# Four chained graph networks: the third network's scores as two one-pass products against stacked key halves, and two norms moved into the second network's last convolution

### What is the reference?

```python
h = relu(layernorm(x)); x = x + L0_gnn(h)          # 4 blocks of attention with 4 heads of 128
h = relu(layernorm(x)); x = x + L1_gnn(h)          # two Chebyshev convolutions: x @ W0 + prop(x) @ W1 + b
h = relu(layernorm(x)); x = x + L2_gnn(h)          # below
h = relu(layernorm(x)); x = x + L3_gnn(h)

# L2_gnn: C, HID, H = 512, 1024, 8;  D = C // H = 64
y = _layernorm(h, ln_att_g, ln_att_b)
q, k, v = (y @ Wq.T + bq, y @ Wk.T + bk, y @ Wv.T + bv)       # each 1250 x 8 heads x 64
scores = q . k / 8 + att_bias                                 # on the edges, per head
out = segment_softmax(scores) @ v
h = h + out @ Wo.T + bo
h = h + silu(_layernorm(h, ln_ff_g, ln_ff_b) @ W1.T + b1) @ W2.T + b2
```

### Which lines change?

Scores of the third network. Each key is split into a high and a low part, both float32r. For an even head the 64 rows of the high part stay and the 64 rows of the low part are copied by DMA into the other 64 partitions of the same tile, and for an odd head the other way round, so that a key tile has 128 rows: high and low of one head. Queries are doubled by DMA (the same 64 rows in both halves), and split by ScalarE and VectorE into high and low, for each row tile once. A score chunk is then the sum of two float32r products of 128 rows: high queries with the stacked keys, low queries with the stacked keys. The heads are taken in the order odd, then even. The odd heads' stacked keys lie where x was, so x goes to device memory and comes back during the last row tile.

Norms. The two norms between conv2 and qkv2 are taken in three batches of row tiles inside conv2, with the transposes of the first four tiles between its matmuls, and the rest inside qkv2.

```diff
@@ -42,6 +42,8 @@
 TURNS_LEFT = NT + 1 - LEAD
+HEAD_ORDER = [1, 3, 5, 7, 0, 2, 4, 6]
@@ -129,6 +131,7 @@
         KEYS = [[part(f"K_high_{c}", aW + 2 * KC * D + c * N, N) for c in range(KC)], T2P[1]]
@@ -289,10 +292,10 @@
         stage("conv2", w0_in=16, w1_in=16, w2_in=16, w3_in=16, hi_ready=2, w_ready=2, upd_done=NT, x_upd=NT)
-        norm_stage("pre2", "relu", transposed=False)
-        norm_stage("z1", "affine", in_parts=True, gb_in=32, cws_ready=1)
-        stage("qkv2", w2_in=16, hi_ready=1, w_ready=1, col_in=16, qbs_ready=1, grp_done=34, out_a=17, out_d=17)
-        att_stage("att2", BH, cws_ready=1, bia_in0=16 * NT, bia_in1=16 * NT)
+        stage("pre2", pre_stats=len(BATCHES), pre_std=len(BATCHES), pre_rstd=len(BATCHES), pre_rows=NT)
@@ -445,11 +448,6 @@
             load(WQ.raw, A["w2"][0], "w0_in")
-            t = at("conv2")
-            for i in range(NT):
-                wait(sp, S["x_upd"], t("x_upd"), i + 1)
-                load(xs_rows[i], X[:, i, :], "x_saved")
@@ -457,6 +455,16 @@
+            for a, b in BATCHES:
+                t = at("conv2")
+                for i in range(a, b):
+                    wait(sp, S["x_upd"], t("x_upd"), i + 1)
+                    load(xs_rows[i], X[:, i, :], "x_saved")
+                t = at("pre2")
+                for i in range(a, b):
+                    wait(sp, S["pre_rows"], t("pre_rows"), i + 1)
+                    load(x2_rows[i], X[:, i, :], "x2_saved")
+            load(WV.raw, A["w2"][2], "w2_in")
@@ -473,6 +481,8 @@
             load(CWR, A["later_rows"][1], "cwr_in")
+            wait(sp, S["s_done"], t("s_done"), BH * (NT - 1) + BH // 2)
+            load_tile(sp, X, x2_dram[:, :].rearrange("(t p) d -> p t d", p=P), "x_back")
             wait(sp, S["max_ready"], t("max_ready"), BH * NT)
@@ -567,6 +577,42 @@
+            def move_keys(k):
+
+                odd, j = STACK_ORDER[k]
+                a, n = CHUNKS[j]
+                to = 64 - 64 * odd
+                for c in range(KC):
+                    wait(gp, S["k_parts"], at("qkv2")("k_parts"), KC * k + c + 1)
+                    gp.dma_start(STACKED[odd][c][to:to + 64, a:a + n].bitcast(F32),
+                                 KEYS[1][c][64 * odd:64 * odd + 64, a:a + n].bitcast(F32)).then_inc(S[f"k_moved{odd}"], 16)
+
+            def double_queries(i):
+
+                if i >= 2:
+                    wait(gp, S["s_done"], at("att2")("s_done"), BH * (i - 1))
+                for half in range(2):
+                    for odd in range(2):
+                        gp.dma_start(T3[64 * half:64 * half + 64, :, 500 * (i % 2) + P * odd:500 * (i % 2) + P * odd + P],
+                                     T2[64 * odd:64 * odd + 64, :, i * P:(i + 1) * P]).then_inc(S[f"q_in{i % 2}"], 16)
+
+            for k in range(3):
+                move_keys(k)
+            gp.wait_ge(S["k_moved1"], 16 * KC * 2)
+            gp.wait_ge(S["k_moved0"], 16 * KC)
+            double_queries(0)
+            move_keys(3)
+            move_keys(4)
+            gp.wait_ge(S["k_moved1"], 16 * KC * 3)
+            gp.wait_ge(S["k_moved0"], 16 * KC * 2)
+            double_queries(1)
+            move_keys(5)
+            for i in range(2, NT):
+                double_queries(i)
+            for k in range(2):
+                gp.wait_ge(S[f"q_in{k}"], 64 * NT // 2)
+            gp.wait_ge(S["k_moved0"], 16 * KC * 3)
@@ -588,6 +634,22 @@
+            def stacked_parts(t, k):
+
+                odd, j = STACK_ORDER[k]
+                a, n = CHUNKS[j]
+                rows = slice(64 * odd, 64 * odd + 64)
+                for c in range(KC):
+                    wait(v, S["k_hi"], t("k_hi"), KC * k + c + 1)
+                    v.tensor_tensor(KEYS[1][c][rows, a:a + n], T3[rows, c, a:a + n], STACKED[odd][c][rows, a:a + n].bitcast(F32), ALU.subtract).then_inc(S["k_parts"], 1)
+
+            def double_parts(t, i):
+
+                a = 500 * (i % 2)
+                for c in range(KC):
+                    wait(v, S["q_hi"], t("q_hi"), KC * i + c + 1)
+                    v.tensor_tensor(KEYS[1][c][:, a:a + 250], T3[:, c, a:a + 250], KEYS[1][c][:, a + 250:a + 500].bitcast(F32), ALU.subtract).then_inc(S["q_parts"], 1)
@@ -756,9 +818,46 @@
-            def update(t, dst, add=True, split_after={}, residual=False, norm_at=None, turn=None):
+            def second_conv(t, t_pre, t_norm, turn):
+
+                def again(k):
+
+                    a, b = BATCHES[k]
+                    for i in range(a, b):
+                        wait(v, S["pre_rows"], t_pre("pre_rows"), i + 1)
+                        o = v.bn_stats(BN[:, i, :], X[:, i, :])
+                    step(o)
+                    statistics(t_norm, k, a, b)
 
                 for i in range(NT):
+                    wait(v, S["upd_done"], t("upd_done"), i + 1)
+                    v.tensor_tensor(X[:, i, :], X[:, i, :], bank(i % 4), ALU.add).then_inc(S["x_upd"], 1)
+                    wait(v, S["x_upd"], t("x_upd"), i + 1)
+                    o = v.bn_stats(BN[:, i, :], X[:, i, :])
+                    if i == 2:
+                        low_part(WK, t, 0)
+                    if i in (3, 7):
+                        step(o)
+                        statistics(t_pre, i // 4, *BATCHES[i // 4], done="pre_stats")
+                        scales(t_pre, i // 4, *BATCHES[i // 4], root="pre_std", done="pre_rstd")
+                        again(i // 4)
+                    if i in (4, 8):
+                        scales(t_norm, i // 4 - 1, *BATCHES[i // 4 - 1])
+                    for d in {4: [0, 1], 5: [2], 6: [3], 8: [4]}.get(i, []):
+                        turn(d)
+                    if i == 5:
+                        low_part(WQ, t, 1)
+                step(o)
+                statistics(t_pre, 2, *BATCHES[2], done="pre_stats")
+                turn(LEAD)
+                scales(t_pre, 2, *BATCHES[2], root="pre_std", done="pre_rstd")
+                again(2)
+
...
+                    if back and i == 0:
+                        v.wait_ge(S["x_back"], 32)
@@ -826,9 +925,15 @@
+                    if stack_keys is not None:
+                        for k in {1: [0], 3: [1], 5: [2, 3], 7: [4]}.get(i, []):
+                            stacked_parts(t, k)
...
+                if stack_keys is not None:
+                    stacked_parts(t, 5)
+                    double_parts(stack_keys, 0)
@@ -909,13 +1014,15 @@
+                    first = h == 0
+                    h = HEAD_ORDER[h] if third else h
@@ -957,6 +1064,8 @@
+                    if third and n % heads == 3 and n < steps - heads:
+                        double_parts(t, n // heads + 1)
@@ -1153,23 +1262,15 @@
-            update(at("conv2"), X, split_after={2: WK, 4: WQ})
...
-            norm(at("pre2"), X, "relu")
-            t = at("z1")
-            for i in range(NT):
-                wait(v, S["xn_ready"], t("xn_ready"), i + 1 - NT)
-                o = v.bn_stats(BN[:, i, :], X[:, i, :])
-            step(o)
-            turn = norm(t, X, "affine", in_parts=True)
-            qkv(at("qkv2"), 0.125, turn, cwr("z1"), True)
+            second_conv(at("conv2"), at("pre2"), at("z1"), turn)
+            qkv(at("qkv2"), 0.125, lambda d: turn(d) if d > LEAD else None, cwr("z1"), True, stack_keys=at("att2"))
...
-            update(at("wo2"), X, split_after={5: WU2[0], 7: WU2[1]}, norm_at=t, turn=turn)
@@ -1198,6 +1299,27 @@
+            def second_rows(t, t_norm):
+
+                def again(k):
+
+                    a, b = BATCHES[k]
+                    roots(t, k, a, b, stats="pre_stats", done="pre_std")
+                    wait(act, S["pre_rstd"], t("pre_rstd"), k + 1)
+                    act.wait_ge(S["x_saved"], 16 * b)
+                    for i in range(a, b):
+                        act.activation(X[:, i, :], X[:, i, :], ACT.Relu, bias=NMR[:, i:i + 1], scale=RSTD[:, i:i + 1]).then_inc(S["pre_rows"], 1)
+
+                turn = norm_turns(t_norm, X, in_batches=True)
+                again(0)
+                for d in range(4):
+                    turn(d)
+                again(1)
+                turn(4)
+                turn(5)
+                again(2)
+                return turn
+
@@ -1307,11 +1429,30 @@
-            def turned_out(t, end):
+            def turned_out(t, end, over=True):
 
                 wait(act, S["out_a"], t("out_a"), 4 * -(-end // 500))
                 wait(act, S["out_d"], t("out_d"), 4 * -(-end // 500))
-                wait(act, S["grp_done"], t("grp_done"), 2 * KC * len(CHUNKS) + end // P)
+                if over:
+                    wait(act, S["grp_done"], t("grp_done"), 2 * KC * len(CHUNKS) + end // P)
+
+            def stacked_parts(t, k):
+
+                odd, j = STACK_ORDER[k]
+                a, n = CHUNKS[j]
+                rows = slice(64 * odd, 64 * odd + 64)
+                turned_out(t, a + n, over=not odd)
+                if odd:
+                    act.wait_ge(S["x2_saved"], 16 * NT)
+                for c in range(KC):
```

(122 more changed lines are left out.)

### What did one profiled run look like?

One profiled execution on the slowest core, in us unless ns is written; L12 is line 12 of the kernel. 1 busy time (PEld: TensorE's weight loads), 2 busy tenths in 40 slices (PEclk: granted clock), 3 DMA queues, 4 the chain that ended last, 5 costly groups with the idle time before them and its releaser, 6 DMA issues.

```text
span 3284.7 us, 41413 instructions
## 1 busy us (share of the span) xinstructions
PE 2936.6 (89%) x16876; PEld 2335.3 (71%) x16876; DVE 1682.8 (51%) x3224; ACT 1098.8 (33%) x1576; POOL 781.6 (24%) x532
## 2 busy tenths in 40 slices
PE   2887539999999999999999999999968999999998
PEld 2786428977799777998788987554556777776744
DVE  7895226657455574555745547231242555555322
ACT  0013126643355442553425544111031333333310
POOL 4888840012234320244202441100000000000000
PEclk9999869999999999999999999999988999999999
DMA  7432269671011110111101124300123435522130
GB/s 225 76 59 33 20 118 326 217 223 48 20 33 34 41 48 15 36 34 30 54 7 43 34 55 112 91 16 13 54 65 86 107 77 123 123 68 76 34 90 31
DMA packets 127241, 245.83 MB, mean 75 GB/s; under 512 B 81750, under 2 KB 83975, under 8 KB 121325
## 3 DMA queue, kind: packets, MB, share of 16 engines
q1 hardware_dynamic: 29326, 152.37, 16.9%
q0 software_dynamic: 91648, 64.84, 10.2%
q10 hardware_dynamic: 6078, 25.97, 2.2%
HBM read 160.83 MB, written 87.59 MB: 76 GB/s over the span
## 4 chain that ended last, share of the span: by engine, by line
PE 68%; DVE 9%; POOL 9%; issue 6%; DMA 5%; ACT 3%; ACTq 0%; POOLq 0%; SPq 0%; DVEq 0%
PE banks L1672 11%; PE banks L1579 8%; PE banks L1662 6%; PE banks L1655 6%; PE banks L1748 5%; POOL cnt_odd L535 4%; PE banks L1588 4%; PE banks L1589 3%; PE banks L1590 3%; PE banks L1598 3%; PE banks L1599 3%; PE banks L1600 3%; POOL cnt_tab L535 3%; DVE arena L929 3%; DMA lc_tab<-arena 3%
## 5 line engine op out<-in xcount | busy, mean ns | idle before, releaser
L1672 PE MATMUL banks<-arena 125*125 125x128 f32 (+1 forms) x4800 | 561.4, 273 | 0.0
L1672 PEld LDWEIGHTS banks<-arena 125*125 125x125 f32 x4800 | 545.6, 189 | 0.0
L929 DVE CUSTOM_DVE_ANT_0 arena<-banks,arena 125x1250 f32<-125x1250 f32 x240 | 427.5, 1781 | 4.8 <-issue 4.7
L1662 PE MATMUL banks<-arena 125*125 125x125 f32 x2400 | 316.5, 280 | 110.5 <-ACT arena L1441 110.2
L560 POOL DMA_INDIRECT bia_tab<-arena x160 | 198.8, 1243 | 828.6 <-DVE arena L905 785.9
L1437 ACT ACTIVATE arena<-banks 125x750 f32<-125x750 f32 x240 | 190.9, 795 | 609.5 <-PE banks L1662 594.9
L1662 PEld LDWEIGHTS banks<-arena 125*125 125x125 f32 x2400 | 288.3, 192 | 136.0 <-ACT arena L1441 113.0
L1441 ACT ACTIVATE arena<-arena 125x1250 f32<-125x1250 f32 x240 | 320.8, 1337 | 78.4 <-DVE arena L932 77.9
L1579 PE MATMUL banks<-arena 128*125 128x512 f32 (+1 forms) x640 | 269.7, 572 | 2.6 <-DVE arena L745 1.0
L928 DVE MEMSET arena<- 125x1 f32 x240 | 14.2, 59 | 491.9 <-PE banks L1648 233.2
L555 POOL DMA_INDIRECT arena<-bia_tab,arena x160 | 201.2, 1258 | 144.3 <-DMA bia_tab<-arena 101.6
(11 more groups left out here) (254 smaller groups left out, 5112.1 us busy)
## 6 DMA issues: line engine op xcount, KB each, us to landing
bia_tab<-arena POOLq DMA_DIRECT2D x9, 5000.0 KB, 69.0
arena<-bia_tab SPq DMA_DIRECT2D x9, 4375.0 KB
arena<-in_w SPq DMA_DIRECT2D x32, 1024.0 KB, 5.1
arena<-lc_tab SPq DMA_DIRECT2D x30, 546.9 KB
arena<-key_dram SPq DMA_DIRECT2D x19, 500.0 KB, 4.1
cnt_tab<-arena ACTq DMA_DIRECT2D x1, 6187.5 KB, 29.4
cnt_odd<-arena ACTq DMA_DIRECT2D x1, 6187.5 KB, 44.8
cnt_tab<-cnt_odd POOLq DMA_DIRECT2D x10, 610.4 KB, 8.9
```

Source lines behind the costliest of these rows:

```text
L929: v.tensor_tensor_reduce(out=pairs(PR[:, n % 2, :]), in0=halves(n % 2), in1=add, scale=1.0, scalar=-3.0e38, op0=ALU.add, op1=ALU.max, accu ...
L1662: o = pe.transpose(hv[:, j // 2, (j % 2) * P:(j % 2 + 1) * P], PR[:, n % 2, j * P:(j + 1) * P], IDENT[0:P, 0:P])
L1672: o = pe.matmul(bank(6 + i % 2)[:, h * dh:(h + 1) * dh], PT[:, n % 2, j * P:(j + 1) * P], V[:, j, h * dh:(h + 1) * dh], start=(j == 0), st ...
```

### How fast was the old version?

| what | value |
|---|---|
| median of 3 runs | 3276.26 us (3274.33 to 3290.82) |
| the profiled execution | 3286.42 us, span 3284.7 us |
| TensorE matmuls busy | 2936.6 us (89% of the span) |
| VectorE, ScalarE, GpSimd busy | 1682.8, 1098.8, 781.6 us |
| mean granted TensorE clock | 0.968 of full speed |
| third network's attention (scores at line 1655) | 2505.0 to 2990.7 us |
| last convolution of the second network ends | 2384 us |

### What did the forecast say?

TensorE was taken to bound the third network's attention. Scores -88, splits +25, late copies with start and x's return +10, and norms -24 sum to -77 us, giving 3199 us, range 3172 to 3232 us.

### Did it help?

The kernel now needs 2.7% less time.

The kernel takes 3191.97 us (median of 4 runs, 3189.34 to 3194.84) against 3279.95 us before (4 runs of that comparison, 3274.33 to 3290.82): ratio 0.9728, 95% interval 0.9699 to 0.9757, so 88 us less. The forecast had started from 3276.26 us, the median of three earlier executions of the kernel before. The profiled execution took 3193.18 us, its span is 3191.2 us.

A forecast was written before the change was run, and what follows sets the result against it.

The forecast's parts named there:

- The scores: Third network's attention: float32 score products of 2.27 us become 1.16 us, 1.1 us less a step, 88 us over 80 steps.
- The next bound: Attention step, scores' end to exponential's end: VectorE and ScalarE need some 4.4 us, TensorE has 4.8 us of other work.
- The extra splits: Attention, VectorE and ScalarE: query splits no longer hide, 2 to 3 us per row tile with row scaling, 25 us lost.
- Late query copies, the start, and x coming back: Attention: late doubled queries by small DMAs beside 5 MB of biases, the start and x's return cost 10 us.
- The way in which the whole gain could have been lost: Attention: query copies queue behind each tile's bias transfer, holding ScalarE 12 us a tile; 112 us lost, about 3290 us.
- The norms: Between conv2 and qkv2: norms leave the path, 29 us shrink to some waits, gain 24 us, less the transposes that move.

### Why was the prediction right?

The change made the kernel 88 us faster (ratio 0.9728, 0.9699 to 0.9757); 3199 us had been forecast and 3192 us were measured. The gain itself had been put at 77 us, 11 us too small; the two times lie closer than that because the kernel before took 3280 us beside it and not the 3276 us that the forecast started from. The main cause is the score product of the third network's attention: with two one-pass products against stacked keys instead of one float32 product, a step of the attention fell from 5.92 to 4.93 us in the steady tiles, and the 76 steps behind the fourth took 73 us less. The second cause are the two norms, which now run inside the convolution before it: 27 us. Each part was run by itself: the norms alone took 28 us off (ratio 0.9921), the scores alone 59 us (0.9811), which add up to the whole within their intervals.

- The scores, forecast as 2.27 us shrinking to 1.16, so 1.1 us a step and 88 us in all. Right in mechanism: they take 1.21 us. The step gave back 0.99 us.
- The next bound, forecast as the way from a step's scores over the row maximum to its exponential, 4.4 us against 4.8 us of TensorE work. This step failed: that way isn't what binds, another loop is. VectorE takes the row maximum of step n (2.43 us) and only then copies the transposed blocks of step n-1 (0.68 us), and the scores of step n+1, which write where those blocks lay, wait for that copy. Scores 1.21 us, from the start of the maximum to the end of the copy 3.23, and the gaps between the engines 0.44 make 4.88 us. TensorE's own work in a step is about 4.6 us, so this loop costs only some 0.3 us a step. The value product doesn't lie in this loop, and with half of it left out the step stayed at 4.92 us while TensorE's idle time before the scores grew from 0.3 to 1.4 us. With VectorE's copy cut from 0.68 to 0.42 us the step fell to 4.67 us and the kernel to 3176.39 us. The forecast could have seen this: before the change a score product began 0.14 us after the end of that copy (2709.29 plus 0.68, against 2710.11), so two limits lay within 0.1 us of each other, and both fell because the scores are in both. The two lines of the kernel before:

```profile
2709.29 0.68 DVE L938 COPY arena<-banks 125x500 f32<-125x500 f32 x1
...
2710.11 2.12 PE L1655 MATMUL banks<-arena 64*125 64x500 f32 x5
```

- The extra splits on ScalarE and VectorE, forecast as 25 us over ten tiles. Wrong in size: they cost next to nothing. ScalarE's four pieces (1.30 us) stand in time in which it waited for VectorE. VectorE's four (1.40 us) stand where it waits for the next scores: its idle time there is 0.34 us in such a step and 1.67 us in others. The steps with a split are 4.94 us long like their neighbours.
- Late query copies, the start, and x coming back, forecast as 10 us together. Measured 15 us: 3.8 us ahead of the first scores (3.5 of them the wait for the split of the first queries), 6.2 us in the first steps, 5.1 us at the end. The 6.2 us hide a stall of 14.4 us at the third step, since shorter scores gain in the first steps too. Its cause was shown: with the 5 MB bias load of the second tile held until the query copies had landed, the stall was gone, the first steps took 29.6 us (41.8 before the change, 48.0 after it), and the kernel took 3173.54 us, 18 us less.
- The way in which the whole gain could have been lost was that these copies queue behind the bias load in every tile, 12 us each time, for about 3290 us. (Ten tiles at 12 us are 120 us against a gain of 112, which makes 3284 us.) It happens once: the first time the copies are issued 12 to 14 us before ScalarE wants them, some 11 us behind the first bias loads, and the last of them lands after 26 us. In later tiles they are issued 2 us ahead of the bias load (2654.0 and 2656.3 us in one tile) and land in 2.9 us, ScalarE wants them at 2670.7, and between 2520 and 2900 us it waits for no DMA at all.
- The norms, forecast as 24 us. Measured 27 us by the landmarks, 28 us with the norms moved alone: of the 29.7 us between the convolution's last product and the first query product 0.8 us are left. The statistics and scalings of the two norms, one after the other on VectorE and ScalarE, filled that hole until 2400.6 us, and the second norm's scale and shift, the transposes and the splits from 2403.9 to 2413.8 us. The DMA with the norm's scale and shift, issued behind the saving of x, took 17.6 us, but ran beside them: VectorE stood idle for it for 3.3 us. It is now issued ahead of the saving.

So errors of size cancelled in part, which was luck: the splits were put 25 us too dear, and against them stood 15 us less gain in the scores (88 forecast, 73 measured behind the fourth step) and 5 us more at the two ends; the norms gave 3 us more. The first four steps are in the measured 15 us and not in the 73.

The cost of the two matmul forms fits what a page states: the Trainium skill, in "FP8 and Floating Point Precision", section "TensorE Precision Notes", says that true FP32 takes four passes through the array. Here the float32 products over 1250 columns took 2.27 us, and each of the two float32r products 0.6 us, a ratio of 3.8. That the float32 product had only 64 rows did not make it faster: in the convolution eight float32 products of 128 rows and 512 columns take 6.87 us, which is 2.1 us for 1250 columns.

### What carries over to other kernels?

A float32 product with 64 rows of contraction was no cheaper for each column here than one with 128 rows. High and low parts of the one operand stacked to 128 rows, with the other operand doubled and split, make it two float32r products, 1.21 us instead of 2.27. Before pricing a shorter product in a software pipeline, write down every loop that goes through it, also those that run through another engine's in-order queue (here maximum, then copy), and take the longest as the new step. Issue small copies that the pipeline needs soon ahead of a bulk load, or let the load wait for them: here that was worth 18 us, a fifth of the whole change.

### What was not expected of the hardware?

Leaving work out made the kernel no faster and its clock lower. With half of the value product gone TensorE was busy for 267.63 of 340 us, with idle pieces of 1.4 us in the ordinary steps, and the granted clock of the stretch fell from 1.00 to 0.91, between the two levels of 2.4 and 1.2 GHz, so parts of some steps ran at the lower one. At 322.68 of 340 us, with pieces of 0.3 us, it had stayed at 1.00.

At the end of the attention a slightly longer wait cost more than its own length. TensorE's last wait for ScalarE was 0.9 us before the change, and the stretch from there to the output projection took 8.0 us at a clock of 1.00. With the norms moved alone the wait was 0.9 us too, and the stretch took 8.5 us at 0.88. In the kernel after the change the wait was 1.84 us, and the stretch took 13.2 us at 0.52. With the scores changed alone (a wait of 1.83 us) and with the bias load held back (1.57 us) it took 13.6 us at 0.50 and 12.0 us at 0.57. But with the shorter copy on VectorE the same wait, 1.82 us, was followed by 9.7 us at 0.82, so the length of that wait alone doesn't decide it. What tips it was not tried.
